# Swin values: two neighbouring window tiles in one product of 128 tokens, with four copies into the block-diagonal buffer

## The chip, the cores and the metric

The kernel runs on one core of a Trainium2 chip. The time is device microseconds of one execution, the median of a few runs. TensorE (PE) multiplies, and its weight loads are listed apart (PEld); VectorE is DVE, ScalarE is ACT, GpSimd is POOL, SyncE is SP.
## What is computed

A vision tower in three stages on four images of 56x56 tokens with 64 channels: a patch embedding with two swin blocks (windows of 7x7 tokens, 8 heads of 8 channels; the second block is shifted by 3), a global attention, and a mixture of eight experts. The change lies in the window attention of the swin blocks, which runs once in each block:

```python
xw = _window_partition(h)                       # windows of N = 49 tokens
qkv = (xw @ qkv_w.T + qkv_b).reshape(B_, N, 3, NH, HD).transpose(2, 0, 3, 1, 4)
q, k, v = qkv
attn = einsum('bhnd,bhmd->bhnm', q * SCALE, k) + rpb[rpi]   # + mask in block 1
attn = softmax(attn, -1)
o = einsum('bhnm,bhmd->bhnd', attn, v).transpose(0, 2, 1, 3).reshape(B_, N, C)
```

The change touches `v` alone: how it is multiplied, and how it gets to the place from which the last product reads it.

## The kernel before

In the window stage (function `windows`, L509) the work unit is a chunk: the eight windows (`NW` = 8 tiles) of one column of windows of one image. A tile holds 49 tokens in a slot of 64. A block has 32 chunks (8 columns x 4 images), the two blocks 64. The stage is entered three times: once for block 0, and in block 1 once for seven columns and once for the last, with another mask. `loop_chunks` runs two chunks' heads ahead of time and then a hardware loop whose body holds four chunks, so the loop branches back after each fourth chunk (L528). Each engine's order is written out by hand, with semaphores between engines.

For a chunk TensorE runs, in the order of `main`:

- `head_keys` (L561): queries and keys, one product of 128x512 into bank 0, for the chunk after next;
- `head_values` (L568): the values of the chunk after next into bank 1. For each of the eight tiles there are two products, with the tile's 64 tokens as weights (65 rows: 64 channels and a row of ones for the bias) and the 64 columns of `wv` moving: one to partitions 0 to 63 and one, with the same numbers, to partitions 64 to 127. That makes 16 products, 32 passes;
- `scores` (L581): two windows' scores for all heads into bank 2 or 3, as two products that go to the two halves of the partitions;
- `transposes` (L589): the softmax of two windows, four transposes of 128x128;
- `weighted` (L601): softmax times values into bank 6, eight small products to four quarters of the partitions; its weights are `vbd`.

The body's order is transposes 0, scores 3, weighted 0, transposes 1, scores 0 of the next chunk, `head_keys`, weighted 1, transposes 2, scores 1, weighted 2, transposes 3, scores 2, `head_values`, weighted 3.

ScalarE (`main` at L664) carries the transposed softmax to SBUF (`evacuate`, L662), takes exponentials (L658), carries queries (L636) and keys (L639) out of bank 0, the values out of bank 1 (`values`, L647), and the outputs (L682). `vbd` is the block-diagonal buffer: its partitions 0 to 63 hold the 49 tokens of the even head of a pair and partitions 64 to 127 those of the odd head, each with 8 columns of 32 and zeros elsewhere. That is why the values stand in PSUM twice: `values` copies from each half of the partitions the heads that belong there, 64x256 elements in each of two copies.

VectorE runs the softmax's maxima (L691), differences (L697), sums (L702), reciprocals (L706) and products (L708). GpSimd copies windows into `ywin` (L543) and spreads the keys by head into `kbd` (L545).

Of the kernel before, what the change touches and what calls it, by code (L numbers as in the profile page):

```python
# [25 lines left out]
B, HW, C = 4, 56, 64  # L26
# [7 lines left out]
NW = HW // WS  # L34
# [4 lines left out]
HP = NH // 2  # L39
# [109 lines left out]
def build(nc, img, out, d):  # L149

    ctx = ExitStack()
    with ctx:
        def sb(name, shape, dt=F32):
            return ctx.enter_context(nc.sbuf_tensor(name, shape, dt))
# [37 lines left out]
        def col(name, p0=0, p1=C):  # L192
            return cols[p0:p1, COLS.index(name):COLS.index(name) + 1]
# [89 lines left out]
        wqk, wv, pw = sb("wqk", [C, BLOCKS, 128]), sb("wv", [C + 1, BLOCKS, C]), sb("pw", [128, BLOCKS, C])  # L283
# [118 lines left out]
        def swin_block(l):  # L402
            shift = SHIFT * l
            with ExitStack() as part:
                def psb(name, shape, dt=F32):
                    return part.enter_context(nc.sbuf_tensor(f"{name}_{l}", shape, dt))

                yo = psb("yo", [128, B, YW, YH])
                ywin = psb("ywin", [C + 1, 2, NW, SLOT])
# [3 lines left out]
                vbd = psb("vbd", [128, 2, NW, HP, 32])  # L413
# [95 lines left out]
                def windows(w_from, w_to):  # L509
                    chunks, pairs = (w_to - w_from) * B, (w_to - w_from) * B * 4  # L510

                    def tokens(b, w):

                        return yo[:, b, bass.ds(WS * w + shift, WS), shift:shift + HW].rearrange("c w (s r) -> c s w r", r=WS)

                    def slots(ap):

                        return ap[:, :, 0:WN].rearrange("c s (w r) -> c s w r", w=WS)
# [3 lines left out]
                    def loop_chunks(e, head, main):  # L522

                        head(0, 0, w_from, 0)
                        head(1, 1, w_from, 1)
                        main(None)
                        with e.Fori(w_from, w_to) as i:  # L528
                            for b in range(B):
                                n = (i - w_from) * B + b  # L530
                                main((n, b, i, b % 2), (n + 2, (b + 2) % B, i + (b + 2) // B, b % 2))

                    QK, V, S, T, O = bank[0], bank[1], (bank[2], bank[3]), (bank[4], bank[5]), bank[6]
                    inverse = bank[7][:, 0:2 * NH].rearrange("q (x h) -> q x h", x=2)

                    with nc.Block() as block:
                        @block.gpsimd
                        def _(e):
                            def head(n, b, w, k):
                                if not (isinstance(n, int) and n < 2):  # L540
                                    e.wait_ge(on["values_ready"].sem, on["values_ready"].at(n - 1))
                                e.nop(nofuse=True)
                                e.tensor_copy(slots(ywin[0:C, k]), tokens(b, w)[0:C]).then_inc(on["windows_staged"].sem, 1)  # L543
                                e.wait_ge(on["keys_evacuated"].sem, on["keys_evacuated"].at(n + 1))
                                e.tensor_tensor(kbd[0:C, k], ksb[:, :, 0:WN].unsqueeze(2).broadcast_to([C, NW, NH, WN]),  # L545
                                                     heads[:].unsqueeze(1).unsqueeze(3).broadcast_to([C, NW, NH, WN]),
                                                     ALU.mult).then_inc(on["keys_by_head"].sem, 1)

                            def main(now, then=None):
                                if now:  # L550
                                    head(*then)
                            loop_chunks(e, head, main)

                        @block.tensor
                        def _(e):
# [7 lines left out]

                            def head_values(n, b, w, k):
                                e.wait_ge(on["values_by_head"].sem, on["values_by_head"].at(n))
                                for s in range(NW):
                                    for half in range(2):
                                        last = e.matmul(V[64 * half:64 * half + 64, s * C:(s + 1) * C], ywin[:, k, s],  # L568
                                                        wv[:, l], start=True, stop=True)
                                last.then_inc(on["values_ready"].sem, 1)  # L570

                            def head(*chunk):
                                head_keys(*chunk)
                                head_values(*chunk)
# [55 lines left out]
                        @block.scalar  # L630
                        def _(e):
                            e.nop(nofuse=True).then_inc(on["probs_evacuated"].sem, 2)

                            def head_keys(n, b, w, k):
                                e.wait_ge(on["qk_ready"].sem, on["qk_ready"].at(n + 1))
                                e.activation(qwin[0:C, k].rearrange("c s t -> c (s t)"), QK[0:C, :], ACT.Identity,  # L636
                                                  scale=SCALE, bias=qbias[:, l:l + 1]).then_inc(on["queries_evacuated"].sem, 1)
                                e.wait_ge(on["keys_by_head"].sem, on["keys_by_head"].at(n))
                                e.activation(ksb[:].rearrange("c s t -> c (s t)"), QK[C:128, :], ACT.Identity,  # L639
                                                  bias=col(f"kb{l}")).then_inc(on["keys_evacuated"].sem, 1)  # L640

                            def values(n, k):

                                e.wait_ge(on["values_ready"].sem, on["values_ready"].at(n + 1))
                                for half in range(2):
                                    at = slice(HD * half, HD * (half + 1))
                                    last = e.copy(vbd[64 * half:64 * half + 64, k, :, :, at].rearrange("t s h c -> t (s h) c"),  # L647
                                                  V[64 * half:64 * half + 64, :].rearrange("t (x c) -> t x c", c=16)[:, :, at])
                                last.then_inc(on["values_by_head"].sem, 1)

                            def head(n, b, w, k):
                                head_keys(n, b, w, k)
                                if n == 0:
                                    values(n, k)

                            def exponentials(n, g):
                                e.wait_ge(on["shifted"].sem, on["shifted"].at(4 * n + g + 3))
                                e.activation(P[:, g, :, 0:WN], P[:, g, :, 0:WN], ACT.Exp).then_inc(on["exponentials_ready"].sem, 1)  # L658

                            def evacuate(n, g):  # L660
                                e.wait_ge(on["probs_transposed"].sem, on["probs_transposed"].at(4 * n + g + 5))
                                e.copy(pT[:, g % 2], T[g % 2][:, :]).then_inc(on["probs_evacuated"].sem, 1)  # L662

                            def main(now, then=None):  # L664
                                if not now:
                                    exponentials(0, 0)
                                    exponentials(0, 1)
                                    return
                                n, b, w, k = now
                                evacuate(n, 0)  # L670
                                exponentials(n, 2)
                                values(n + 1, 1 - k)
                                exponentials(n, 3)
                                evacuate(n, 1)
                                head_keys(*then)
                                evacuate(n, 2)
                                exponentials(n + 1, 0)
                                exponentials(n + 1, 1)
                                evacuate(n, 3)
                                e.wait_ge(on["outputs_ready"].sem, on["outputs_ready"].at(n + 1))  # L680
                                e.nop(nofuse=True)
                                e.copy(tokens(b, w), slots(O[:].rearrange("c (s t) -> c s t", s=NW))).then_inc(on["outputs_evacuated"].sem, 1)  # L682
                            loop_chunks(e, head, main)
# [44 lines left out]
                    h, g = chunks + 2, pairs  # L728
# [174 lines left out]
        with ExitStack() as part:  # L903
            def psb(name, shape, dt=F32):
                return part.enter_context(nc.sbuf_tensor(name, shape, dt))
# [478 lines left out]
        with ExitStack() as part:  # L1384
# [8 lines left out]
            at = psb("at", [TP, GW, E], U32)  # L1393
# [321 lines left out]
```

## Time and profile before

| what | value |
|---|---|
| median of 3 runs | 2698.55 us (2697.78 to 2701.89) |
| the profiled execution's own time | 2707.18 us |
| its span, first to last instruction | 2705.4 us |
| its mean granted TensorE clock | 0.928 |
| PE busy | 2288.3 us (85%), 16488 instructions |
| PEld busy | 1079.6 us (40%) |
| DVE busy | 1719.9 us (64%) |
| ACT busy | 1243.8 us (46%) |
| POOL busy | 873.7 us (32%) |
| window stage of block 0, 200 to 500 us of the span: PE busy | 288.62 of 300 us |

The busy share of PE counts the length of pipelined matmuls, which overlap, so it doesn't say that TensorE is at its peak. What the stage is bound by is read from the order in which instructions wait for each other in one chunk.

### The profile page before, as it was taken

The numbers are of one execution on the slowest core, as the hardware profiler recorded it, in microseconds if no ns is written. First come the engines' busy times: TensorE is split into PE (matmuls) and PEld (weight loads), VectorE is DVE, ScalarE is ACT, GpSimd is POOL, SyncE is SP. The second block draws the span as 40 slices with busy tenths as digits, with TensorE's granted clock in tenths as the row PEclk, the third lists the DMA queues.
The fourth block names the chain that finished last, engine by engine and source line by source line (L and its number), as shares of the span: only waits on it lengthen the run. The fifth ranks groups of instructions, "written<-read, shape, count | busy, mean of one in ns | idle before, by whom it ended". The sixth has DMA issues, their size and how long they took to land. (4 is left out here: it accounts for less than half of the span.)

```text
span 2705.4 us, 45373 instructions
## 1 busy us (share of the span) xinstructions
PE 2288.3 (85%) x16488; PEld 1079.6 (40%) x16488; DVE 1719.9 (64%) x3459; ACT 1243.8 (46%) x2262; POOL 873.7 (32%) x471
## 2 busy tenths in 40 slices
PE   3259999896599988895699999989999999479997
PEld 0135555343355544343243333334333434434443
DVE  5669999566599985567355645655555554746664
ACT  1246676465466655565033333333333333156664
POOL 4746666224466655123000000000000000736565
PEclk9999999997599998995599999999999998589999
DMA  0000000000000000002000000000000000000000
GB/s 23 4 1 1 0 0 0 2 0 4 0 1 0 0 0 1 3 2 68 0 1 1 1 0 1 1 1 1 1 1 1 1 1 1 0 16 11 11 11 14
DMA packets 8667, 12.63 MB, mean 5 GB/s; under 512 B 4055, under 2 KB 6092, under 8 KB 8300
## 3 DMA queue, kind: packets, MB, share of 16 engines
q1 hardware_dynamic: 8556, 11.14, 1.6%
q8 instruction: 71, 1.16, 0.2%
q14 instruction: 40, 0.33, 0.0%
HBM read 4.71 MB, written 3.21 MB: 3 GB/s over the span
## 5 line engine op out<-in xcount | busy, mean ns | idle before, releaser
L245 POOL TENSOR_TENSOR stat<-stat,neghalf 112x8 f32<-112x8 f32 x116 | 193.1, 1665 | 1317.8 <-DVE stat L219 1313.7
L1219 ACT ACTIVATE pexp<-bank 128x448 f32<-128x448 f32 x672 | 314.6, 549 | 576.5 <-PE bank L1144 505.3
L1254 DVE TENSOR_REDUCE tmx<-bank 128x1 f32<-128x896 f32 x300 | 327.5, 1092 | 305.7 <-PE bank L1126 304.2
L545 POOL TENSOR_TENSOR kbd<-ksb,heads 64x3136 f32<-64x3136 f32 x70 | 387.3, 5533 | 261.3 <-ACT ksb L639 261.3
L1126 PE MATMUL bank<-kno,qp 64*128 64x448 f32 x1400 | 360.1, 589 | 60.2 <-DVE tmx L1254 45.7
L1166 PE MATMUL bank<-pexp,vst 128*64 128x448 f32 x1344 | 296.4, 555 | 0.0
L1144 PE MATMUL bank<-qp,kno 64*128 64x448 f32 x1344 | 286.9, 541 | 0.0
L581 PE MATMUL bank<-kbd,qwin 113*64 113x392 f32 x1060 | 242.4, 538 | 0.2
L1126 PEld LDWEIGHTS bank<-kno,qp 64*128 64x128 f32 x1400 | 114.0, 191 | 273.1 <-DVE tmx L1254 211.3
L258 PE MATMUL bank<-ident,normed 112*64 112x112 f32 x576 | 99.6, 339 | 142.2 <-DVE normed L225 141.1
L691 DVE TENSOR_REDUCE mx<-bank 128x8 f32<-128x392 f32 x262 | 147.5, 563 | 94.0 <-PE bank L581 93.6
L658 ACT ACTIVATE P<-P 128x392 f32<-128x392 f32 x262 | 141.6, 541 | 130.0 <-DVE P L697 129.8
L1144 PEld LDWEIGHTS bank<-qp,kno 64*128 64x128 f32 x1344 | 132.0, 188 | 124.0 <-issue 117.6
L589 PE MATMUL bank<-ident,P 128*128 128x128 f32 x1024 | 171.4, 291 | 6.0 <-DVE P L708 3.6
L225 DVE TENSOR_TENSOR normed<-cent,stat 112x512 f32<-112x512 f32 x116 | 93.9, 810 | 106.5 <-POOL stat L245 106.4
L1548 ACT ACTIVATE ehid<-bank,cols_sb 128x896 f32<-128x896 f32 x112 | 112.6, 1006 | 93.4 <-PE bank L1594 93.3
L662 ACT COPY pT<-bank 128x512 f32<-128x512 f32 x256 | 148.5, 580 | 10.8 <-PE bank L589 6.1
L708 DVE TENSOR_TENSOR P<-P,bank 128x392 f32<-128x392 f32 x259 | 146.2, 564 | 8.9
L1166 PEld LDWEIGHTS bank<-pexp,vst 128*64 128x64 f32 x1344 | 79.1, 136 | 177.6 <-ACT pexp L1219 93.8
L702 DVE TENSOR_REDUCE total<-P 128x8 f32<-128x392 f32 x259 | 143.3, 553 | 6.2
L697 DVE TENSOR_TENSOR P<-bank,mx 128x392 f32<-128x392 f32 x262 | 146.2, 558 | 0.2
L258 PEld LDWEIGHTS bank<-ident,normed 112*64 112x64 f32 x576 | 75.1, 145 | 168.3 <-issue 165.7
(167 smaller groups left out, 3401.5 us busy)
## 6 DMA issues: line engine op xcount, KB each, us to landing
kno<-kno SPq DMA_DIRECT2D x4, 784.0 KB, 7.3
out<-xr SPq DMA_DIRECT2D x28, 112.0 KB
px<-in_x SPq DMA_DIRECT2D x4, 196.0 KB
ew<-in_ew SPq DMA_DIRECT2D x3, 256.0 KB
biasT<-in_ext SPq DMA_DIRECT2D x1, 704.0 KB
biasQ<-in_extq SPq DMA_DIRECT2D x1, 704.0 KB
qwin<-in_ident SPq DMA_DIRECT2D x32, 9.4 KB
pew<-in_pew SPq DMA_DIRECT2D x1, 256.0 KB
```

Of the source, the lines that this page charges most:

```text
L245: e.tensor_tensor(stat[:, 4, :], stat[:, 3, :], neghalf[:], ALU.pow).then_inc(on["rstd_ready"].sem, 1)
L258: last = e.transpose(bank[half][0:C, w * TP:(w + 1) * TP], normed[:, k, half * 4 + w, :], ident[0:TP, 0:TP])
L545: e.tensor_tensor(kbd[0:C, k], ksb[:, :, 0:WN].unsqueeze(2).broadcast_to([C, NW, NH, WN]), heads[:].unsqueeze(1).unsqueeze(3).broadcast_to ...
L581: last = e.matmul(S[g % 2][64 * a:64 * a + 64, 0:NH * WN], qwin[:, k, s], kbd[:, k, s].rearrange("c h t -> c (h t)"), start=True, stop=True)
L589: last = e.transpose(T[g % 2][:, 128 * hp:128 * hp + 128], P[:, g, 2 * hp:2 * hp + 2].rearrange("q h t -> q (h t)"), ident[:])
L662: e.copy(pT[:, g % 2], T[g % 2][:, :]).then_inc(on["probs_evacuated"].sem, 1)
L691: e.tensor_reduce(out=mx[:, g % 2], in_=S[g % 2][:, 0:NH * WN].rearrange("q (h t) -> q h t", h=NH), axis=AX, op=ALU.max).then_inc(on["maxi ...
L1126: last = e.matmul(M[:, half, 0:HALF], qp[at, b % 2, first_of(s):first_of(s) + 128], kno[at, b + 1, HALF * c:HALF * (c + 1)], start=True, s ...
L1144: e.matmul(S[(t + half) % 4][:, 0:HALF], kno[at, b + 1, 128 * (t + half):128 * (t + half + 1)], qp[at, b % 2, HALF * q:HALF * (q + 1)], st ...
L1166: last = e.matmul(O[C * half:C * half + C, 0:HALF], vst[:, b % 2, t], pexp[:, t % 8], start=t < 2, stop=False)
L1219: e.activation(pexp[:, t % 8], S[t % 4][:, 0:HALF], ACT.Exp).then_inc(on["attn_exponentials"].sem, 1)
L1254: e.tensor_reduce(out=tmx[:, s, c // 2:c // 2 + 1], in_=M[:, :, 0:HALF], axis=mybir.AxisListType.XY, op=ALU.max).then_inc(on["side_taken"] ...
```

## The change

TensorE: four products instead of sixteen. Each takes two neighbouring tiles, 128 slots of tokens, as weights, and writes 128 partitions by 64 columns; the values are no longer in PSUM twice. Even tiles are then in partitions 0 to 63 and odd tiles in 64 to 127. ScalarE: four copies of 64x128 elements instead of two of 64x256, one for each pair of half of the buffer and half of the partitions, two of them to the other half of the partitions. All semaphores stay as they were.

```diff
 def head_values(n, b, w, k):
     e.wait_ge(on["values_by_head"].sem, on["values_by_head"].at(n))
-    for s in range(NW):
-        for half in range(2):
-            last = e.matmul(V[64 * half:64 * half + 64, s * C:(s + 1) * C], ywin[:, k, s],
-                            wv[:, l], start=True, stop=True)
+    for g in range(NW // 2):
+        last = e.matmul(V[:, g * C:(g + 1) * C], ywin[:, k, 2 * g:2 * g + 2].rearrange("c s t -> c (s t)"),
+                        wv[:, l], start=True, stop=True)
     last.then_inc(on["values_ready"].sem, 1)
...
     for half in range(2):
         at = slice(HD * half, HD * (half + 1))
-        last = e.copy(vbd[64 * half:64 * half + 64, k, :, :, at].rearrange("t s h c -> t (s h) c"),
-                      V[64 * half:64 * half + 64, :].rearrange("t (x c) -> t x c", c=16)[:, :, at])
+        for a in range(2):
+            last = e.copy(vbd[64 * half:64 * half + 64, k, a::2, :, at],
+                          V[64 * a:64 * a + 64, 0:NW // 2 * C].rearrange("t (g h c) -> t g h c", h=HP, c=16)[:, :, :, at])
     last.then_inc(on["values_by_head"].sem, 1)
```

On TensorE, at the end of a chunk's body, the rows read as follows; L580/L581 are scores, L567/L568 the values, L600/L601 the weighted sums, L588/L589 transposes. Before:

```order
L581 MATMUL bank<-kbd,qwin 64x392 x2
L568 MATMUL bank<-wv,ywin 64x64 x16
L594 REGISTER_ALU
L601 MATMUL bank<-pT,vbd 32x64 x8
L589 MATMUL bank<-ident,P 128x128 x4
```

and now:

```order
L580 MATMUL bank<-kbd,qwin 64x392 x2
L567 MATMUL bank<-wv,ywin 128x64 x4
L593 REGISTER_ALU
L600 MATMUL bank<-pT,vbd 32x64 x8
L588 MATMUL bank<-ident,P 128x128 x4
```

Nothing changes its place; the product of values now spans 128 partitions, as the transposes do, between scores that go to halves and weighted sums that go to quarters.

## Rows read from the trace of the kernel before

**Rows 1.** Busy times by stretch: stretch, its us, PE, PEld, DVE, ACT, POOL, granted clock.

```profile
200.00:500.00 300.00, 288.62 (x4106) 156.06 (x4102) 271.18 (x625) 206.69 (x408) 190.66 (x63) 1.00 0.00 0
```

**Rows 2.** Timeline of PE, one chunk: start us, us, engine, line, operation [idle before].

```profile
312.69 1.12 PE L561 MATMUL bank<-ywin,wqk 64*128 64x512 f32 x2
...
315.90 0.43 PE L601 MATMUL bank<-pT,vbd 128*32 128x64 f32 x16 [0.30 <-ACT pT L662]
...
316.85 0.88 PE L581 MATMUL bank<-kbd,qwin 113*64 113x392 f32 x4
317.56 1.10 PE L568 MATMUL bank<-wv,ywin 65*64 65x64 f32 x32
318.59 0.43 PE L601 MATMUL bank<-pT,vbd 128*32 128x64 f32 x16
318.95 0.66 PE L589 MATMUL bank<-ident,P 128*128 128x128 f32 x4
...
321.30 0.88 PE L581 MATMUL bank<-kbd,qwin 113*64 113x392 f32 x4
322.11 0.69 PE L561 MATMUL bank<-ywin,wqk 64*128 64x512 f32 x1
```

**Rows 3.** Timeline of ACT in the same chunk.

```profile
313.85 0.68 ACT L636 ACTIVATE qwin<-bank,qbias 64x512 f32<-64x512 f32 x1
314.56 0.69 ACT L639 ACTIVATE ksb<-bank,cols_sb 64x512 f32<-64x512 f32 x1
315.26 0.59 ACT L662 COPY pT<-bank 128x512 f32<-128x512 f32 x1
...
317.83 0.57 ACT L662 COPY pT<-bank 128x512 f32<-128x512 f32 x1
...
320.56 0.73 ACT L647 COPY vbd<-bank 64x256 f32<-64x256 f32 x2
322.01 0.54 ACT L658 ACTIVATE P<-P 128x392 f32<-128x392 f32 x1 [0.71 <-DVE P L697]
```

**Rows 4.** Timeline of POOL in the same chunk.

```profile
315.32 5.53 POOL L545 TENSOR_TENSOR kbd<-ksb,heads 64x3136 f32<-64x3136 f32 x1 [3.64 <-ACT ksb L639]
```

**Rows 5.** Groups by line, shapes apart, 200 to 500 us: count, busy us, mean ns, idle before.

```profile
L568 PE MATMUL bank<-wv,ywin 65*64 65x64 f32 x1024 | 35.3, 222 | 0.0
L561 PEld LDWEIGHTS bank<-ywin,wqk 64*128 64x128 f32 x62 | 9.1, 184 | 18.9 <-issue 18.9
```

**Rows 6.** Timeline of PEld: the same load in one chunk, and router loads.

```profile
312.69 0.29 PEld L561 LDWEIGHTS bank<-ywin,wqk 64*128 64x128 f32 x2 [0.61 <-issue]
...
2401.20 0.86 PEld L1586 LDWEIGHTS bank<-wr,xn 64*112 64x112 f32 x8 [1.25 <-ACT xn L1538]
...
2403.47 0.17 PEld L1586 LDWEIGHTS bank<-wr,xn 64*112 64x112 f32 x1
```

**Rows 7.** Busy times around the loads of rows 8 and 6; columns as in rows 1.

```profile
2299.00:2303.30 4.30, 3.72 (x18) 3.34 (x17) 3.28 (x3) 0.63 (x1) 4.05 (x3) 0.50 0.00 0
2401.00:2402.10 1.10, 0.90 (x10) 0.88 (x10) 0.00 (x0) 1.07 (x2) 0.00 (x0) 1.00 0.00 0
```

**Rows 8.** Timeline of PEld, the global attention's outputs.

```profile
2299.66 3.33 PEld L1334 LDWEIGHTS bank<-out,kno 128*112 128x112 f32 x16 [0.65 <-DVE cent L1350]
```

**Rows 9.** Lines' instructions: count, shortest/median/longest ns, first and last start.

```profile
L1334 PEld LDWEIGHTS bank<-out,kno x224: 277/299/302, 2282.6 to 2350.6; 128*112 128x112 f32 x112
...
L363 ACT COPY patchT<-bank x14: 252/252/252, 19.4 to 88.6; 128x112 f32<-128x112 f32 x14
```

**Rows 10.** Timeline of PE where the loop branches back.

```profile
308.94 0.43 PE L601 MATMUL bank<-pT,vbd 128*32 128x64 f32 x16
309.55 0.63 PE L589 MATMUL bank<-ident,P 128*128 128x128 f32 x4 [0.18 <-issue]
```

**Rows 11.** Timeline of PEld, transposes in the global attention.

```profile
1542.68 1.01 PEld L1121 LDWEIGHTS bank<-ident,kno 64*128 64x128 f32 x15 [0.70 <-DVE qp L1273]
...
1543.61 0.14 PEld L1121 LDWEIGHTS bank<-ident,kno 64*128 64x128 f32 x1
```

## The prediction

> **What bounds the kernel now.** I read the busy times of the window stage first. PE is busy for 288.62 of 300 us and the granted clock is 1.00, the full 2.4 GHz [rows 1]. That share counts overlapping matmuls, so it doesn't say which wait ends last. For that I followed one chunk on the timelines of PE and ACT [rows 2, 3], from one `head_keys` product to the next.
>
> The product of keys and queries starts at 312.69 and is done at 313.81 (312.69 + 1.12). ACT starts the queries' copy at 313.85, the keys' copy directly behind it at 314.56, and the softmax copy directly behind that at 315.26, done at 315.85. The weighted sums that need this copy start at 315.90. From there PE runs without a pause: transposes, scores 316.85, **values 317.56**, weighted sums 318.59, transposes 318.95, scores, two more groups, scores 321.30, and the next `head_keys` at 322.11. That closes the circle: 322.11 - 312.69 = 9.42 us, and each step starts when the one before it lets it. So in the steady state a chunk takes 9.42 us, and the product of values is in the circle with no slack. It takes 318.59 - 317.56 = 1.03 us there. What it gains or loses, each chunk gains or loses, until another wait takes over.
>
> The nearest other wait is the softmax copy that the weighted sums behind the values need. It ends at 318.40 [rows 3]; with the 0.05 us that lay between such a copy and its reader above (315.85 to 315.90) they could start at 318.45. So a faster product of values can give back at most 318.59 - 318.45 = 0.14 us a chunk. GpSimd isn't in the way: its `kbd` is done at 320.85 [rows 4], 0.45 us before the scores that read it at 321.30 [rows 2].
>
> **The change, part by part.**
>
> *Fewer passes on PE.* The 16 products are 32 passes, run as 16 pairs, since the two halves of the partitions work side by side: the group takes 1.10 us with the last pass at 0.222 us [rows 2, 5], so a pair comes every (1.10 - 0.22) / 15 = 0.059 us. Now there are 8 passes, none with a partner, and each must load 128 columns of weights instead of 64. So the question is what a load of 128 columns costs. The first of two such loads for the `head_keys` product lets the second start 0.29 - 0.184 = 0.106 us later [rows 5, 6]. Eight router loads of 112 columns, with only 8 columns moving behind each, took 0.86 us with 0.17 us for one: (0.86 - 0.17) / 7 = 0.099 us a step at a granted clock of 1.00, which for 128 columns is 0.113 us [rows 6, 7]. The 64 columns that move take no longer than today's pair, 0.059 us, so the load sets the step. I take 0.113 us, the row with the most steps; the ends are 0.106 us and what the next paragraph gives.
>
> Can a load run behind the previous pass? The loads for the global attention's outputs have 112 columns and 65 moving, nearly our shape. Sixteen take 3.33 us and a single one 0.30, so they step at (3.33 - 0.30) / 15 = 0.202 us, at a granted clock of 0.50, the lower level of 1.2 GHz [rows 7 to 9]. Twice the router's 0.099 is 0.198 us: 65 moving columns cost hardly more than 8, so they do run behind the load. Halved for the full clock and scaled to 128 columns 0.202 is 0.115 us. For the upper end I take the 0.106 of the bare load, brought to this clock and width (2 x 0.106 x 112 / 128 = 0.186), and count the rest, 0.016, as fixed in time: 0.106 + 0.016 = 0.122 us. The Trainium skill has a rule against it: "TensorE: Matmul & The Clock Gate", Part 3, "The mechanism", says that a weight load overlaps matmuls under way only where the row groups differ, and ours would all use the same rows. By it the sum would be that of rival 3 below; the trace disagrees as far as these loads go.
>
> *One more switch.* The scores go to halves of the partitions, as the values did. From the scores to the values it took 317.56 - 316.85 = 0.71 us; from scores to `head_keys`, which spans 128 partitions, 322.11 - 321.30 = 0.81 us [rows 2]. The new values span 128 partitions too, so 0.10 us is added ahead of them. Behind them nothing changes: the last pair starts at 317.56 + 1.10 - 0.22 = 318.44 and the weighted sums follow 0.15 us later.
>
> *Sum on PE.* 0.10 (switch) + 8 x 0.113 (one exposed load and seven steps) + 0.15 (last pass to weighted sums) = 1.15 us against 1.03: **0.12 us more** a chunk. With 0.106 it is 0.07 more, with 0.115 0.14, with 0.122 0.20. A quarter of the passes thus buys nothing, since today's two halves together load 128 columns in 0.059 us.
>
> *Four copies on ACT.* One copy of 128x112 lasts 0.252 us [rows 9], so I take 0.26 for 64x128: 4 x 0.26 = 1.04 us against 0.73 [rows 3], 0.31 more. The exponential behind them waits 0.71 us for VectorE's differences [rows 3], which covers it. The upper end is today's length for each, 0.73 / 2: 4 x 0.365 = 1.46, 0.73 more, which is 0.02 past the cover. The lower end is no more than today, which gains nothing as ACT waits anyway. The consumer, next chunk's weighted sums, comes microseconds later. Cost: 0.
>
> *Which chunks.* 64 chunks have this step in their body. The six products ahead of the loops lie beside GpSimd's 5.53 us for `kbd` [rows 4], so they cost nothing. 64 x 0.12 = 7.7 us. The profiled execution took 2707.18 us, 8.6 more than the median, so it would come out near 2714.9; against the median of 2698.55 I predict **2706.2 us**. A measurement of this kernel can tell about 0.2% from no change, 5.4 us.
>
> **The rivals.**
>
> 1. *The branch hides a quarter.* After each fourth chunk the transposes behind the weighted sums start late, 309.55 - 308.94 = 0.61 us behind them instead of 0.36 [rows 2, 10]. If the loop's branch is timed from the softmax copy and not from the weighted sums, these 0.25 us swallow the 0.12: 48 chunks, 5.8 us, 2704.3. With a step of 0.106 it is 48 x 0.07 = 3.4, or 2701.9, within 0.2%. The rows can't exclude it, since copy and weighted sums keep the same distance everywhere.
> 2. *Faster: the loads step as transposes' do.* Fifteen transposes with weights of 128 columns and 64 moving load in (1.01 - 0.14) / 14 = 0.062 us each [rows 11]. Then values take 0.10 + 8 x 0.062 + 0.15 = 0.75 us, 0.28 less, of which the softmax copy lets 0.14 through: 64 x 0.14 = 9.0, 2689.6 us. It decides below a step of (1.03 - 0.25) / 8 = 0.098 us. Against it: a transpose is one pass and these are two, and the `head_keys` loads in this very loop step at 0.106. The Trainium skill's "TensorEngine Tiling", "Instruction Overhead", points the same way as this rival: about 60 cycles for a matmul however few columns move, so a quarter of the passes should be cheaper; it counts no weight load.
> 3. *Load and pass take turns.* A step is then 0.106 + 0.059 = 0.165 us, values take 1.57 us, 0.54 more, 34.6 us in all: 2733 us. The loads of the global attention's outputs speak against it [rows 7, 8].
> 4. *No effect.* The 0.07 end, or a wait that I take for part of the circle and that has slack: within 0.2%, 2699 to 2703.
> 5. *ACT or the clock.* Copies between halves of the partitions could last over 0.365 us each, or PE, with fewer columns moving, be granted less than 1.00. At 0.45 us a copy ACT is 0.36 us past its cover: 23 us, 2722.
>
> **How the numbers follow.** Forecast with all chunks 0.50; rival 1 0.22; rival 2 0.08; rival 3 0.05; rival 4 0.10; rival 5 0.05. In the forecast the time is over 5.4 us longer for a difference above 0.084 us a chunk, which I give 0.85 of its chance; in rival 1 it takes 0.112 us, 0.6 of its chance. Slower: 0.43 + 0.13 + 0.05 + 0.05 = 0.66, say 0.65. Faster: 0.08. Same: 0.27. The range reaches down to rival 4, 2699.5, and up to 64 x 0.20 = 12.8 us more, 2711.4, rounded up to 2712; outside it are rivals 2, 3 and 5, 0.18.
>
> **What would show it.** Values: eight passes with loads of about 0.19 us each, stepping at 0.106 to 0.122 us, from scores to values 0.81 us instead of 0.71, from values to weighted sums about 1.05. A circle of some 9.54 us from one `head_keys` to the next, the granted clock still 1.00, four copies of about 0.26 us and ACT's wait behind them down from 0.71 to near 0.4. A step under 0.098 us, a circle of 9.28, or ACT without a wait there would make the forecast wrong.

## The result and the profile after

| | before | after |
|---|---|---|
| median, on one chip in turn | 2697.11 us (8 runs, 2695.28 to 2701.89) | 2707.64 us (8 runs, 2702.37 to 2708.96) |
| the profiled execution's own time | 2707.18 us | 2704.43 us |
| its span | 2705.4 us | 2702.6 us |
| its mean granted clock | 0.928 | 0.900 |
| PE instructions | 16488 | 14808 |
| PE / PEld / ACT busy | 2288.3 / 1079.6 / 1243.8 us | 2284.6 / 1067.5 / 1265.4 us |

The change is slower: ratio 1.003, interval 1.0021 to 1.0039, which is 5.7 to 10.5 us. The two profiled executions stand the other way round, so their spans must not be compared; the chunks and the entries of the window stage have to be read apart. Nor do the two mean clocks compare: the profile of before books the time ahead of 203 us as 1.00, though its first `head_keys` takes 2.07 us there, as at 0.50.

The busy times of the same stretch as in [rows 1] (columns as there) look alike: 794 PE instructions fewer, the clock still 1.00, and 0.38 us less of PE. Nothing in them tells which way the time went.

```profile
200.00:500.00 300.00, 288.24 (x3312) 150.28 (x3310) 269.52 (x622) 215.63 (x468) 189.29 (x63) 1.00 0.00 0
```

One chunk tells it. The timeline of PE after the change, with a branch at its start, and then from one `head_keys` to the next:

```profile
305.56 1.10 PE L567 MATMUL bank<-wv,ywin 65*128 65x64 f32 x8
306.59 0.43 PE L600 MATMUL bank<-pT,vbd 128*32 128x64 f32 x16
307.20 0.63 PE L588 MATMUL bank<-ident,P 128*128 128x128 f32 x4 [0.18 <-issue]
...
310.34 1.12 PE L561 MATMUL bank<-ywin,wqk 64*128 64x512 f32 x2
...
314.50 0.88 PE L580 MATMUL bank<-kbd,qwin 113*64 113x392 f32 x4
315.31 1.10 PE L567 MATMUL bank<-wv,ywin 65*128 65x64 f32 x8
316.35 0.43 PE L600 MATMUL bank<-pT,vbd 128*32 128x64 f32 x16
...
319.86 1.12 PE L561 MATMUL bank<-ywin,wqk 64*128 64x512 f32 x2
```

The circle is 319.86 - 310.34 = 9.52 us, where it was 9.42 [rows 2]. From scores to values it takes 0.81 us (was 0.71), from values to weighted sums 1.04 (was 1.03). Behind the branch the transposes still follow the weighted sums by 307.20 - 306.59 = 0.61 us [rows 10].

The loads of these eight passes on the timeline of PEld, and the line's durations (ns, shortest/median/longest, first and last start):

```profile
315.31 0.97 PEld L567 LDWEIGHTS bank<-wv,ywin 65*128 65x128 f32 x8 [0.61 <-issue]
```

```profile
L567 PEld LDWEIGHTS bank<-wv,ywin x560: 186/192/333, 173.6 to 1065.6; 65*128 65x128 f32 x187
```

Eight loads step at (0.97 - 0.19) / 7 = 0.111 us. Narrow windows of PE's timeline show the second pass and the last one:

```profile
315.47 0.39 PE L567 MATMUL bank<-wv,ywin 65*128 65x64 f32 x2
...
316.14 0.28 PE L567 MATMUL bank<-wv,ywin 65*128 65x64 f32 x1
```

The first step is 315.47 - 315.31 = 0.16 us, and the six others take (316.14 - 315.47) / 6 = 0.112 each. The weighted sums, at 316.35, follow the last pass by 0.21 us; before it was 0.15.

On ACT the four copies and the wait behind them, which was 0.71 us [rows 3]:

```profile
308.78 1.06 ACT L647 COPY vbd<-bank 64x128 f32<-64x128 f32 x4
310.23 0.54 ACT L658 ACTIVATE P<-P 128x392 f32<-128x392 f32 x1 [0.38 <-DVE P L697]
```

Over 64 chunks 0.10 us makes 6.4 us (6.5 in the expectations below). Why did the profiled execution of the change then take less time than that of before? Because the kernel before happened to be late at its first two entries. Busy times at the second, before and then after; the granted clock is the third number from the end:

```profile
725.00:730.00 5.00, 3.92 (x13) 0.90 (x10) 3.74 (x8) 1.53 (x3) 5.00 (x2) 0.50 0.00 0
...
740.00:745.00 5.00, 5.00 (x80) 3.20 (x76) 3.76 (x9) 1.44 (x4) 5.00 (x2) 0.73 0.02 3
```

```profile
725.00:730.00 5.00, 3.64 (x30) 1.22 (x28) 4.72 (x12) 2.28 (x5) 3.18 (x2) 0.85 0.00 0
730.00:735.00 5.00, 4.56 (x50) 2.00 (x50) 4.67 (x12) 4.18 (x10) 0.78 (x1) 1.00 0.01 3
```

Before the stage's heads PE waits for `ywin` and is granted 0.50, the lower level of 1.2 GHz. In this execution of before that lasted beyond 740 us, and the first two chunks of the loop, each from one `head_keys` to the next, took 14.94 and 12.21 us; in that of the change 1.00 was back by 730 us, and they took 12.96 and 9.58. At the first entry it was 14.86 and 12.30 against 13.99 and 9.52. There are three such entries, each worth some us, and they fall otherwise in each execution, which makes most of the spread between the profiled executions; outside the chunks of the loops these differ by up to 3.4 us too.

### The profile page after: what moved, and what is told of

Its sections match the earlier page's. It is cut to its first block and busy times, and to the rows that moved or that the text cites. A ratio compares the mean times of both kernels' runs of the same rounds, so it can differ in the third digit from the quotient of the medians.

```text
span 2702.6 us, 42147 instructions
## 1 busy us (share of the span) xinstructions
PE 2284.6 (85%) x14808; PEld 1067.5 (39%) x14808; DVE 1719.6 (64%) x3459; ACT 1265.4 (47%) x2396; POOL 874.1 (32%) x471
## 5 line engine op out<-in xcount | busy, mean ns | idle before, releaser
L580 PE MATMUL bank<-kbd,qwin 113*64 113x392 f32 x1060 | 238.8, 531 | 0.2
L588 PE MATMUL bank<-ident,P 128*128 128x128 f32 x1024 | 168.1, 287 | 6.0 <-DVE P L708 3.6
```

The source lines that it names most:

```text
L580: last = e.matmul(S[g % 2][64 * a:64 * a + 64, 0:NH * WN], qwin[:, k, s], kbd[:, k, s].rearrange("c h t -> c (h t)"), start=True, stop=True)
L588: last = e.transpose(T[g % 2][:, 128 * hp:128 * hp + 128], P[:, g, 2 * hp:2 * hp + 2].rearrange("q h t -> q (h t)"), ident[:])
```

## The experiments

Three questions: what sets the step of the products, whether ACT has a part in it, and whether the change also moves the entries. They ran in three sets, each beside its own runs of before. The first three had before at 2700.17 us (23 runs). Half the columns, the idle products in before and in the change, and the moved values had it at 2696.46 (19 runs). The others, with before and its idle products once more, had it at 2697.64 (16 runs).

### Eight products of 64 tokens

Still one copy of the values in PSUM and four copies on ACT, but each tile is multiplied by itself, even tiles to the lower half of the partitions and odd ones to the upper half.

```diff
-    for g in range(NW // 2):
-        last = e.matmul(V[:, g * C:(g + 1) * C], ywin[:, k, 2 * g:2 * g + 2].rearrange("c s t -> c (s t)"),
+    for s in range(NW):
+        at, g = 64 * (s % 2), s // 2
+        last = e.matmul(V[at:at + 64, g * C:(g + 1) * C], ywin[:, k, s],
                         wv[:, l], start=True, stop=True)
```

> The layout and the four copies of the change, but its four products of 128 tokens are split into eight of 64, even tiles to partitions 0 to 63 and odd tiles to 64 to 127: 16 passes in 8 pairs, in the scores' tiling, so no switch ahead of them. If the loads of 128 columns and the extra switch make the change slower: pairs step at 0.059 us, the values take about 0.10 + 8 x 0.059 = 0.6 us to the weighted sums but those wait for the softmax copy, so the circle is 9.28 us (9.42 before, 9.52 with the change), 64 x 0.14 = 9 us under the kernel before, about 2688 us. If the number of passes or instructions counted (rival): slower than the change, circle over 9.6. If the four copies, two of them across the halves, were the loss (rival): no better than the change, about 2707 us.

Measured: 2697.16 us (2693.42 to 2704.44, 12 runs), ratio 0.9989 (0.9979 to 0.9999). The timeline of PE, and of ACT in the same chunk:

```profile
314.50 1.12 PE L561 MATMUL bank<-ywin,wqk 64*128 64x512 f32 x2
...
318.66 0.88 PE L581 MATMUL bank<-kbd,qwin 113*64 113x392 f32 x4
319.37 0.64 PE L568 MATMUL bank<-wv,ywin 65*64 65x64 f32 x16
320.26 0.43 PE L601 MATMUL bank<-pT,vbd 128*32 128x64 f32 x16 [0.25 <-ACT pT L663]
...
323.77 1.12 PE L561 MATMUL bank<-ywin,wqk 64*128 64x512 f32 x2
```

```profile
319.64 0.56 ACT L663 COPY pT<-bank 128x512 f32<-128x512 f32 x1
...
322.23 1.06 ACT L648 COPY vbd<-bank 64x128 f32<-64x128 f32 x4
323.67 0.54 ACT L659 ACTIVATE P<-P 128x392 f32<-128x392 f32 x1 [0.38 <-DVE P L698]
```

The same tokens take 0.64 us in pairs of 64 columns and 1.10 us in passes of 128. The switch is gone (0.71 from scores to values), and now the softmax copy, done at 320.20, is what the weighted sums wait for, as the prediction's bound of 0.14 us had it: a chunk takes 323.77 - 314.50 = 9.27 us, 9.28 in most. The circle did what the theory said, and both rivals fall: twice the change's passes didn't make it slower, and the four copies, two of them across the halves as in the change, left ACT 0.38 us of wait. The time did not follow: 64 x 0.14 = 9.0 us should have gone and about 3 did. (Chunks with a branch gain less; in the traces 58 of the 64 chunks together are 7.5 us shorter.) The missing 5 us or so aren't located: the granted clock at the second entry of the profiled execution was still 0.50 from 725 to 730 us, but so it was in that of before above.

### Four copies alone

Before's sixteen products, but ACT's two copies cut in four.

```diff
-    last = e.copy(vbd[64 * half:64 * half + 64, k, :, :, at].rearrange("t s h c -> t (s h) c"), ...)
+    for a in range(2):
+        last = e.copy(vbd[64 * half:64 * half + 64, k, a::2, :, at],
+                      V[64 * half:64 * half + 64, :].rearrange("t (g a h c) -> t a g h c", a=2, h=HP, c=16)[:, a, :, :, at])
```

> The 16 products of the kernel before, with each of the two copies split in two (even and odd tiles, 64x128 elements, no crossing of halves). If ACT's wait behind the copies covers them: circle 9.42 us, time as before, 2697 us within 0.2%; the copies take 1.06 us instead of 0.73 and the wait behind them shrinks from 0.71 to 0.38. If ACT is part of the loss (rival): circle about 9.5, 6 us or more slower.

Measured: 2699.81 us (10 runs), ratio 0.9999 (0.9988 to 1.001), circle 9.42 us. On ACT:

```profile
316.62 0.84 ACT L648 COPY vbd<-bank 64x128 f32<-64x128 f32 x4
318.06 0.54 ACT L659 ACTIVATE P<-P 128x392 f32<-128x392 f32 x1 [0.60 <-DVE P L698]
```

These copies cost nothing. They are shorter than expected, 0.84 us instead of 1.06, and none of them crosses the halves; that the change's own four, 1.06 us, cost nothing either is shown by the experiment before this one. The whole 0.10 us is the products'.

### The products twice

```diff
-    for g in range(NW // 2):
+    for g in (*range(NW // 2), *range(NW // 2)):
```

> The change with its four products issued twice, 16 passes instead of 8. If the values are in the circle without slack and each pass costs a load of 128 columns: 8 x 0.119 = 0.95 us more a chunk, circle 10.47 us, 64 x 0.95 = 61 us over the change, about 2768 us. If there is slack somewhere in the circle (rival): less than that, by the slack; if load and pass hid better in a longer row, a step under 0.119 us.

Measured: 2770.51 us (one run). PE, from one `head_keys` to the next:

```profile
326.76 1.12 PE L561 MATMUL bank<-ywin,wqk 64*128 64x512 f32 x2
...
331.73 2.00 PE L567 MATMUL bank<-wv,ywin 65*128 65x64 f32 x16
333.66 0.43 PE L600 MATMUL bank<-pT,vbd 128*32 128x64 f32 x16
...
337.17 1.12 PE L561 MATMUL bank<-ywin,wqk 64*128 64x512 f32 x2
```

Eight more passes last 2.00 - 1.10 = 0.90 us, 0.112 each, and the circle grows from 9.52 to 10.41 us: by 0.89, all of it. So the step is 0.112 us, not the 0.119 expected, and nothing in the circle absorbs it.

### Half the columns

Is that step the load, or the 64 columns that move? The loop's products move 32 columns.

```diff
+    width = C if isinstance(n, int) and n < 2 else C // 2
-        last = e.matmul(V[:, g * C:(g + 1) * C], ..., wv[:, l], start=True, stop=True)
+        last = e.matmul(V[:, g * C:g * C + width], ..., wv[:, l, 0:width], start=True, stop=True)
```

> The change with 32 moving columns instead of 64 in each product of the loops' bodies; it leaves out channels 32 to 63 of the values of all but the first two chunks of an entry. If the load alone sets the step: eight passes step at 0.119 us as in the change, circle 9.52 us. If load and moving columns take turns in part (rival): the step falls towards the bare load's 0.106 us, by up to 0.013 us a step and 0.1 us a chunk, circle down to 9.42 us.

Measured: 2703.27 us (one run), circle 9.49 us. PE, with the second pass from a narrow window, and PEld:

```profile
304.15 1.08 PE L568 MATMUL bank<-wv,ywin 65*128 65x32 f32 x8
...
304.28 0.39 PE L568 MATMUL bank<-wv,ywin 65*128 65x32 f32 x2
```

```profile
304.14 0.97 PEld L568 LDWEIGHTS bank<-wv,ywin 65*128 65x128 f32 x8 [0.61 <-issue]
```

Eight loads take 0.97 us with 32 moving columns as with 64. The 0.03 us of the circle are the first step, 304.28 - 304.15 = 0.13 us instead of 0.16; from the second pass on a step is 0.111 to 0.112 us in both, and the weighted sums follow the last pass by the same 0.21 us. So the load alone sets the step from the second pass on, and in the first step the moving columns still count, as the rival had it for all of them.

### Idle products at the entries, before and change

To take the entries out of the comparison, six products that nobody reads were put into each entry of both kernels, where PE waits: three behind the first chunk's values, one and two among its scores. Before with them ran twice.

```diff
+def idle_products(times):
+    for _ in range(times):
+        e.matmul(T[1][:, :], ident[0:TP, :], normed[:, 0].rearrange("t w c -> t (w c)"), start=True, stop=True)
...
     if chunk[0] == 0:
+        idle_products(3)
...
     scores(0, 1, 0)
+    idle_products(1)
     scores(0, 2, 0)
+    idle_products(2)
```

Before with them:

> The kernel before, with six products of 128x512 that nobody reads put where TensorE waits at each of the three entries of the window stage: three behind the first chunk's values, one and two between the first scores. Theory: the runs of one kernel differ by up to 12 us because the granted clock, 0.50 when an entry begins, rises to 1.00 early in some and late in others (10 us into the loop). With work in the waits it rises early each time: the loop's first two intervals between head_keys products are at most 13.8 and 9.5 us in all three entries, the runs lie within some 5 us of each other, and the median is that of the kernel's own fastest runs or better, 2690 to 2696 us. If something else spreads the runs (rival): the spread stays over 8 us and the median near 2699.

> The kernel before with the six idle products at each entry once more, as the base for the other kernels of this call: about 2692 us, 4 to 5 us under the kernel before.

Measured: 2691.86 us (2687.52 to 2695.35, 10 runs), ratio 0.9979 (0.997 to 0.9989), and 2691.20 us (2687.79 to 2695.46, 7 runs), ratio 0.9969 (0.9954 to 0.9983). Work that nobody reads makes the kernel some 5 to 6 us faster, with the steady circle at 9.42 us as ever. But the runs still spread over 7.8 and 7.7 us, not the 5 expected (before in the same sets: 11.9 and 11.8), so the clock doesn't come back early each time.

The change with them:

> The change with the same six idle products at each entry. If the change costs what its circle shows (9.52 against 9.42 us, 64 times) and the rest is the entries' clock: 6.5 us over the kernel before with the same products, within 1.5 us. If the change itself also moves the clock's rise, as the medians of 10.5 us apart could mean (rival): 9 us or more over it.

Measured: 2703.71 us (2698.47 to 2705.94, 10 runs), ratio 1.0018 (1.0006 to 1.0031): 11.85 us over before with the same products, by the medians. The circle accounts for 6.4. The rival, that the change also moves the clock's rise, gains; what the change does differently ahead of the loops is to run fewer passes there.

### The change with as many passes ahead of the loops

Only the heads' products are altered: for the first two chunks of an entry the eight half-width products of the first experiment are issued twice, 32 passes as before the change. The loops keep the change's four products.

```diff
 def head_values(n, b, w, k):
+    if isinstance(n, int) and n < 2:
+        for s in (*range(NW), *range(NW)):
+            at, g = 64 * (s % 2), s // 2
+            last = e.matmul(V[at:at + 64, g * C:(g + 1) * C], ywin[:, k, s], wv[:, l], start=True, stop=True)
+        last.then_inc(on["values_ready"].sem, 1)
+        return
```

> The change with the six idle products, and with the values of the two chunks ahead of each loop as sixteen products of 64 columns, as many passes side by side as in the kernel before; the loops keep the change's four products. If the change's passes ahead of the loop let the granted clock rise later (theory): the entries come back to those of the kernel before, and only the circle is left, 6.5 us over the kernel before with idle products, about 2698.5 us. If they have no part in it (rival): 11 to 12 us over it, as without this, about 2703.7 us.

Measured: 2695.25 us (2693.52 to 2699.3, 10 runs), ratio 0.9992 (0.9982 to 1.0001). That is 4.05 us over before with the idle products, nearer to the theory's 6.5 than to the rival's 11 to 12, and 8.5 us under the kernel that differs from it in these products alone. That one ran in another set; each against before with the idle products of its own set, the difference is 11.85 - 4.05 = 7.8 us. The two ratios' intervals don't touch. The second entry on PE's timeline, first with the change's eight passes in the heads, then with thirty-two:

```profile
710.02 2.07 PE L561 MATMUL bank<-ywin,wqk 64*128 64x512 f32 x2 [8.48 <-POOL ywin L543]
712.03 1.97 PE L567 MATMUL bank<-wv,ywin 65*128 65x64 f32 x8
...
719.64 1.12 PE L561 MATMUL bank<-ywin,wqk 64*128 64x512 f32 x2 [1.30 <-POOL ywin L543]
720.69 1.97 PE L567 MATMUL bank<-wv,ywin 65*128 65x64 f32 x8
...
733.29 1.12 PE L561 MATMUL bank<-ywin,wqk 64*128 64x512 f32 x2
```

```profile
706.83 1.97 PE L569 MATMUL bank<-wv,ywin 65*64 65x64 f32 x32
...
714.44 1.12 PE L561 MATMUL bank<-ywin,wqk 64*128 64x512 f32 x2 [1.26 <-POOL ywin L543]
715.49 1.15 PE L569 MATMUL bank<-wv,ywin 65*64 65x64 f32 x32
...
724.78 1.12 PE L561 MATMUL bank<-ywin,wqk 64*128 64x512 f32 x2
```

And the granted clock in the stretches behind the idle products, columns as in [rows 1], in the same order:

```profile
715.00:720.00 5.00, 3.70 (x6) 1.25 (x6) 0.00 (x0) 0.10 (x1) 4.58 (x2) 0.77 0.00 0
720.00:725.00 5.00, 5.00 (x18) 2.55 (x16) 0.75 (x2) 2.65 (x3) 2.73 (x1) 0.57 0.00 0
725.00:730.00 5.00, 5.00 (x12) 1.57 (x11) 4.37 (x10) 1.08 (x2) 3.26 (x2) 0.75 0.01 3
```

```profile
710.00:715.00 5.00, 3.74 (x7) 1.25 (x6) 0.00 (x0) 0.00 (x0) 4.38 (x2) 0.80 0.00 0
715.00:720.00 5.00, 5.00 (x49) 2.15 (x48) 2.58 (x5) 3.56 (x5) 2.93 (x1) 1.00 0.00 0
```

In both the first group of values takes 1.97 us at the lower level: the heads' products are no shorter or longer in themselves. In both the second `head_keys` runs at the full clock. Then the first kernel falls back to the lower level for its second values (1.97 us) and what follows, while the second stays at 1.00 (values 1.15 us). The first chunk of the loop takes 13.65 us in the first and 10.34 in the second. In these profiled executions all three entries of the first were late (15.35, 13.65, 13.55 us) and none of the second (10.25, 10.34, 10.24). Before with idle products stood between them, with one late in the first run's profile and two in the second's.

The starts of `head_keys` in each trace divide the window stage into what the entries cost and what the loops cost. The sums below are of one profiled execution for each kernel, before with idle products of two:

| kernel | passes for a chunk's values ahead of the loop | first two chunks of the three entries, as the 14.94 and 12.21 us above | the other 58 chunks |
|---|---|---|---|
| before | 32 | 76.42 us | 550.47 us |
| four copies alone | 32 | 72.56 us | 550.40 us |
| the change | 8 | 68.45 us | 556.75 us |
| before, idle products | 32 | 62.35 and 66.02 us | 550.40 and 550.39 us |
| the change, idle products | 8 | 71.17 us | 556.40 us |
| the change, idle products, more passes | 32 | 59.45 us | 556.36 us |

In the loops the change costs 6.0 to 6.4 us whatever the entries do, and of the 12.0 us between the last two kernels' profiled executions (spans of 2703.7 and 2691.7 us) 11.7 lie in the entries. The last kernel's 4.05 us over before are less than its loops cost; its entries came out earlier in the profile than those of before with idle products (59.45 against 62.35 and 66.02 us). Two things limit what this shows. Thirty-two passes don't always bring the clock back: before with idle products fell back in the same way at its second entry,

```profile
711.41 1.12 PE L561 MATMUL bank<-ywin,wqk 64*128 64x512 f32 x2 [1.15 <-POOL ywin L543]
712.46 1.89 PE L568 MATMUL bank<-wv,ywin 65*64 65x64 f32 x32
...
724.97 1.12 PE L561 MATMUL bank<-ywin,wqk 64*128 64x512 f32 x2
```

and the half-width kernel with the same entries (below) had two of three late in its profile. So the passes shift how often an entry is late; they don't settle it. And the change without idle products was not later at its entries than the two kernels above it with 32 passes, in the one execution that was profiled.

### Better versions

Two more steps combine what was learned. With the values cheap, they need not stand ahead of the one copy that the weighted sums wait for. So `head_values` is moved one group of weighted sums earlier on PE, and on ACT the softmax copy goes ahead of the exponential that stood before it:

```diff
     scores(n + 1, 1, 1 - k)
+    head_values(*then)
     weighted(n, 2, k)
     transposes(n, 3)
     scores(n + 1, 2, 1 - k)
-    head_values(*then)
     weighted(n, 3, k)
...
-    exponentials(n + 1, 1)
     evacuate(n, 3)
+    exponentials(n + 1, 1)
```

With the half-width products and nothing at the entries:

> Eight products of 64 tokens as in the first experiment, moved to behind scores 1 of the next chunk, where TensorE waits for ACT's copies of queries and keys, and on ACT the last softmax copy of a chunk put ahead of the exponential that waits for VectorE. If the circle is as told (TensorE without a pause from weighted sums 2 to head_keys, values in it): the values' 1.03 us leave that row of work and 0.16 us come in at the new place: 9.42 - 1.03 + 0.10 + 0.16 = 8.65 us a chunk, or VectorE becomes the bound first: its four rounds of 2.13 us make 8.53, with its waits up to 8.9. 64 x 0.5 to 0.77 = 32 to 49 us less, 2650 to 2667 us. If the circle ran through another engine (rival): under 15 us less.

Measured: 2678.15 us (2677.46 to 2681.21, 4 runs), ratio 0.9937 (0.9921 to 0.9954): 18 us less, not the 32 to 49 expected. The circle is 9.12 us, not 8.65 to 8.9, but it is that in every chunk, also behind the branch. PE and DVE show the new waits:

```profile
302.44 1.12 PE L561 MATMUL bank<-ywin,wqk 64*128 64x512 f32 x2
...
305.20 0.64 PE L568 MATMUL bank<-wv,ywin 65*64 65x64 f32 x16
305.77 0.43 PE L601 MATMUL bank<-pT,vbd 128*32 128x64 f32 x16
...
310.01 0.66 PE L589 MATMUL bank<-ident,P 128*128 128x128 f32 x4 [0.30 <-DVE P L709]
...
311.56 1.12 PE L561 MATMUL bank<-ywin,wqk 64*128 64x512 f32 x2
```

```profile
305.42 0.57 DVE L692 TENSOR_REDUCE mx<-bank 128x8 f32<-128x392 f32 x1 [0.26 <-PE bank L581]
```

The values now cost 0.57 us and hold up no copy; the transposes wait for VectorE's last step of the softmax instead. VectorE comes next, but it isn't the bound alone: once a chunk it waits 0.26 us for the scores, so the new circle runs through both engines.

The half-width products in all chunks, with the entries as in the last experiment (idle products, thirty-two passes in the heads), and then the moved order with the same entries:

> The half-width products of the first experiment in the loops, with the six idle products and the sixteen products ahead of each loop. Its circle is 9.28 us. If the entries' clock took the gain of the first experiment (theory): 64 x 0.14 = 9 us under the kernel before with idle products, about 2683 us. If the loss sits elsewhere (rival): about 2689 us, 3 us under it.

> The values beside ACT's copies (circle 9.11 us, no pause at the branch) with the six idle products and the sixteen products ahead of each loop. Theory: 48 x 0.31 + 16 x 0.54 = 23.5 us under the kernel before with idle products, about 2668.5 us. Rival, if the entries don't gain from it: about 2675 us, as close to the run without them as 3 us.

Measured: 2682.27 us (2681.41 to 2686.77, 4 runs), ratio 0.9938 (0.9921 to 0.9955), and 2667.86 us (2666.56 to 2672.69, 4 runs), ratio 0.989 (0.987 to 0.991). Against before with idle products that is 8.9 and 23.3 us less, where 9 and 23.5 were expected. The gain of the half-width products, of which without this some 3 us arrived, now arrives whole. That it was the entries which took it in the first experiment is likely by this, but the median of four runs doesn't show where it went. The last version is some 30 us faster than before and 40 faster than the change.

## Why the prediction was right, and where not

*What bounds the kernel.* The rigid circle was right. Doubling the products passed their whole 0.89 us on, and the softmax copy took over at 0.14 us, as worked out.

*The step.* 0.113 us was taken, 0.112 measured. That the load hides the moving columns, from the second pass on, is shown by the 32-column run. The Trainium skill's "TensorE: Matmul & The Clock Gate", Part 3, "The mechanism", would have loads overlap passes only where the row groups differ; the trace disagrees, with 0.112 us a step where rival 3 had 0.165. The early finish of rival 2, loads as fast as a transpose's 0.062, did not come.

*The switch.* 0.10 us was taken and 0.10 measured.

*The sum.* The term mis-sized is "8 x 0.113 (one exposed load and seven steps) + 0.15 (last pass to weighted sums)". From the first pass to the last it took 316.14 - 315.31 = 0.83 us, not 0.90: there were seven steps, the first of them 0.05 us longer, and no eighth. And from the last pass to the weighted sums it took 0.21, not 0.15; a pass that spans 128 partitions lasts about as much longer, 0.28 us instead of 0.22. The two nearly cancel: 0.10 us more a chunk instead of 0.12, 6.4 us instead of 7.7.

*ACT.* Four copies of 0.26 us behind a cover of 0.71 us: 1.06 measured for 1.04 taken, 0.38 us of wait left, and no cost in the first experiment, which has the same four copies and the shorter circle. Rival 5 falls in its ACT part.

*Which chunks.* All 64. Rival 1 falls: a chunk with the branch takes 9.75 us or more where it took 9.65. Rival 4, no effect, falls with the 0.10 us of each chunk.

*The step that failed* is the one on the products ahead of the loops, "so they cost nothing". Beside GpSimd's `kbd` they do lie, and their own duration is hidden. But they are also what PE does while the clock is low. With idle products in both kernels, 8 passes for a chunk there instead of 32 made the kernel 7.8 to 8.5 us slower, and in the profiled executions that time lies at entries where the clock came back late. The prediction had the clock only inside rival 5, and as a lower clock in the loops; it was 1.00 there.

How much of this is in the change as it was made is not settled. By the medians the change costs 10.5 us, 4.1 beyond the circle's 6.4; by the interval of the ratio (5.7 to 10.5) anything from about nothing to 4. Its profiled execution is not later at the entries than that of before, and the medians of before alone lie between 2696.46 and 2700.17 us in the four sets. That the predicted 2706.2 us came so close is in part luck: the sum was 1.3 too large, the base of three runs 1.4 above the median of eight, and an entry term of up to 4 was missing.

Also open is why the clock falls back more often with the eight passes. They are fewer instructions, fewer loads and fewer columns at once, none of these was varied alone at the entries, and each kernel's entries were seen in one or two profiled executions only.

## What to carry to other kernels

Count what a product loads, not how many products there are: where the loads set the pace, joining two column halves into one full-width product saved nothing here, since two halves side by side load 128 columns in about half the time (0.06 against 0.11 us). Before work is made cheaper in a loop, look at what the same line does ahead of the loop, where the engine may be keeping its clock up. And when executions of one kernel differ by several us, compare chunk with chunk and entry with entry first.

## What the runs showed of the hardware

- Products on the two halves of the partitions load side by side: eight pairs of 64 columns took 0.64 us, a pair every (0.64 - 0.22) / 7 = 0.06 us with the last pass from [rows 5], against 0.11 for each load of 128.
- Sixty-four and thirty-two moving columns take the same time behind a 128-column load: 0.97 us for eight loads in both, and 0.111 to 0.112 us a step from the second pass on. Only the first step shows the columns, 0.16 against 0.13 us.
- Four ACT copies of 64x128 take 0.84 us where each stays in its half of the partitions, and 1.06 us where two of them go to the other half, though a single one lasts 0.26 us in both. The sources are strided differently too, so the cause was not separated.
- The granted clock can rise for one product and fall back at once: 2.07 us for `head_keys`, then 1.12, then 1.97 for values that take 1.10 at the full clock (the change with idle products, second entry; before with them falls back there too, to 1.89).
